# The output bias added to the residual by GpSimd instead of by a product of a row of ones on TensorE

## The chip, the cores and the metric

The kernel runs on one core of a Trainium2 chip. The metric is the device time in microseconds (us) from start to end of one execution; the median of three runs is compared.

## The reference

A batch of 32 sequences of 750 frames with 8 channels goes through one tokenizer and one layer. Cut to what matters:

```python
# tokenizer: windows of 16 frames, stride 8 -> S = 92 tokens a sequence, D = 128
h = einsum('bnk,kd->bnd', patches, W) + b
# attention, on x = layernorm(h)
xn   = x / max(norm(x) * H ** -0.5, EPS) * ln_g
act  = silu(xn @ uv_w.T + uv_b);  u, v, base = act[..., :256], act[..., 256:512], act[..., 512:]
q, k = rope(base * gamma[0] + beta[0]), rope(base * gamma[1] + beta[1])
kern = square(relu((q @ k^T + w_bias[idx]) / sqrt(128)))
out  = (u * (kern @ v)) @ o_w.T + o_b          # o_b: the output bias
h    = h + out + x
# feed-forward: layernorm(h), rounded to fp8 by one scale of the whole tensor, times a rounded weight
h    = h + ffn(layernorm(h))
```

## The kernel before

The 2944 rows of tokens (32 sequences of 92) are worked on in G = 8 groups of 4 sequences, T = 368 rows each, and a group in NT = 3 tiles of 128 rows (the last one overlaps the second). Each engine runs a program of its own, written out by hand as a software pipeline of steps k = -3 to 7, and the engines meet at semaphores. In a step an engine works on several groups at once: in step k the attention products of group k, the features (uT, vv, base) of group k+1, the first normalisation of group k+2, the tokenizer product of group k+3, and the second normalisation of group k-1. On every engine the order is that of the program.

What a group passes through, with the names of the tiles and the lines:

- TensorE: tokenizer product into `h_ps` (L425, and a product of a row of ones with the tokenizer's bias, L430), transposes of `xn` (L460), features `base`, `vv`, `uT` (L314 to L316, L443), scores (L346), kernel times values (L475), output projection (L499 and L504), transposes of `yn` (L368).
- ScalarE: `xn` (L621), the kept residual, which it writes to `h2` from `h_ps` and which raises `res_ready` (L587), the three silus (L565), relu and square of the scores (L577, L579, the second raises `kern_ready`).
- GpSimd, in a step k: `pcos` = base x cos of group k+1 (L707); the power for the second normalisation of group k-1 (L725), for which it waits for VectorE's `powin2` (L881); `psin` = swapped base x sin of group k+1 (L716), for which it waits for a DMA that swaps the halves of `base` (in the last group ScalarE computes the swapped half instead, and `psin` comes before the power); `yn` of group k-1 (L732); the power for the first normalisation of group k+3 (L745).
- VectorE, in a step k: `join` of group k-1 (L861: `h2` = bank of the output projection + `h2`), scores plus their bias for group k (`ssum`, L927), statistics and means (L868, L875, L948, L955), first halves of the rotation of q and k of group k+1 from `pcos` (L844), the offset `nmr` (L886), gates `prod` = kv x u (L836), `xnTl` (L972), the rest of the rotation from `psin` (L852).

The output projection of a group adds up seven products of the program in one PSUM bank, `so_ps`: first a product of `ones2` with the row of the bias (L499, 384 columns, `start=True`), then for each half c of the 256 features and each of three tiles a product with `wo` (L504, which the trace counts as two instructions each). The last group writes three banks instead, with one product of ones for each (L387) and its projection at L380, so that its three tiles can be joined one by one (`join_tile`, L909). `row2` and `ones2` also serve the tokenizer's bias and the bias of `vv`, and stay.

After the groups comes a tail: the largest magnitude of all of `yn`, the rounding of `yT` to fp8 values on VectorE (L1061, L1067, L1072), the products with the rounded weight on TensorE (L534), and the stores.

Of the kernel before, what the change touches and what calls it, by code (L numbers as in the profile page):

```python
# [29 lines left out]
D = 128  # L30
E = 256
GB = 4
G = SEQS // GB
# [3 lines left out]
NT = len(TILE)  # L37
# [12 lines left out]
R_B, R_OB, R_VB, NROW = 0, D, 2 * D, 2 * D + E  # L50
# [5 lines left out]
def build(nc, patches, tok_w, uv_t, o_t, ffn_w, cols, rows, bias_t, consts, out):  # L56
    ctx = ExitStack()
    with ctx:
        def sb(name, shape, dt=F32):
            return ctx.enter_context(nc.sbuf_tensor(name, shape, dt))  # L60

        def sem(name):
            return ctx.enter_context(nc.semaphore(name))
# [14 lines left out]
        rowf = sb("rowf", [1, NROW])  # L78
        row2 = sb("row2", [128, NROW], F32R)
        ones2 = sb("ones2", [128, 128], F32R)  # L80
        zeros = sb("zeros", [128, 512], BF16)

        tq = sb("tq", [128, S])
# [39 lines left out]
        h2 = sb("h2", [128, G * NT * D])  # L123
# [16 lines left out]
        h_ps, tr_ps, ring, kv_ps, so_ps = (bank[0], bank[4]), bank[1], bank[2:4], bank[5:7], bank[7]  # L140
        ffn_ps = (*ring, *kv_ps, *h_ps, tr_ps, so_ps)

        def sems(*names):
            return [sem(name) for name in names]
# [17 lines left out]
        res_ready, xn_ready, xnT_ready, silu_done, swp_silu, yT_ready, yn_rest_ready = sems(  # L162
            "res_ready", "xn_ready", "xnT_ready", "silu_done", "swp_silu", "yT_ready", "yn_rest_ready")
# [15 lines left out]
        wout_ready = sem("wout_ready")  # L179
        ffn_ready, out_ready, last_ready, out_done = sems("ffn_ready", "out_ready", "last_ready", "out_done")  # L180

        block = ctx.enter_context(nc.Block())

        class Group:
# [22 lines left out]
        def wait(eng, s, value):  # L207

            if not isinstance(value, int) or value > 0:
                eng.wait_ge(s, value)  # L210
# [10 lines left out]
        def steps(eng, step, to=G):  # L221

            for k in range(FIRST, to + 1):
                step(Group(0, k))
# [6 lines left out]
        def out_bank(j):  # L231

            return (so_ps, h_ps[0], h_ps[1])[j]
# [20 lines left out]
        def by_seq(ap):  # L254
            return ap.rearrange("p (b s) -> p b s", b=GB)

        def every_seq(ap, n=128):
            return ap.unsqueeze(1).to_broadcast([n, GB, S])


        @block.sync
        def _(sp):
            def load_x(g):
                sp.dma_start(xT[g.par][:, :], patches[:, bass.ts(g.n, T)]).then_inc(x_in[g.par], 16)

            load_x(Group(0, 0))
            sp.dma_start(wuv[:, :], uv_t).then_inc(uv_in, 16)
            sp.dma_start(con[:, :], consts).then_inc(con_in, 16)
            load_x(Group(0, 1))
            sp.dma_start(col[:, :], cols).then_inc(col_in, 16)  # L270
            sp.dma_start(biasT[:, :], bias_t).then_inc(bias_in, 16)
            sp.dma_start(wo[:, :, :], o_t.rearrange("(c p) d -> p c d", p=128)).then_inc(wo_in, 16)
            sp.dma_start(wffn[:, :], ffn_w).then_inc(ffnw_in, 16)

            def step(k):
                g = k + 3
                if g.there() and g.c >= 2:
                    wait(sp, h_ready, g.n - 1)
                    load_x(g)
                g = k + 1  # L280
                if g.there() and not g.last():


                    wait(sp, silu_done, 5 * g.n + 1)
                    for lo, hi in ((0, 64), (64, 0)):
                        sp.dma_start(bswp[g.par][lo:lo + 64, :], base[g.par][hi:hi + 64, :]).then_inc(swapped[g.par], 16)

            steps(sp, step)


            for n in range(G - 1):
                sp.wait_ge(out_ready, n + 1)
                store_tiles(sp, n)
                if n == 3:
                    store_ends(sp, 0, 4)
                if n == 5:
                    store_ends(sp, 4, 6)
            sp.wait_ge(last_ready, 1)
            store_ends(sp, 6, 8)
            sp.wait_ge(out_done, 16 * (G + 3))  # L300
# [3 lines left out]
        def _(pe):  # L304
            mm = nc.tensor.matmul
# [69 lines left out]
            def output_by_tile(g):  # L375

                prods = prod[g.par], wo

                def part(j, c):
                    return mm(out_bank(j)[:, 0:D], prods[0][:, c, TILE[j]:TILE[j] + 128], prods[1][:, c, :],  # L380
                              start=False, stop=(c == 1))

                pe.wait_ge(h2_ready, g.n)
                pe.wait_ge(kern_ready, G)
                pe.wait_ge(res_ready, G)
                for j in range(NT):
                    mm(out_bank(j)[:, 0:D], ones2[:, :], row2[:, R_OB:R_OB + D], start=True, stop=False)  # L387
                pe.wait_ge(prod_ready, 2 * g.n + 1)
                part(0, 0)
                part(1, 0)  # L390
                pe.wait_ge(prod_ready, 2 * g.n + 2)
                part(0, 1).then_inc(o_tile_ready, 1)
                part(1, 1).then_inc(o_tile_ready, 1)
                part(2, 0)
                part(2, 1).then_inc(o_tile_ready, 1)
# [8 lines left out]
            def step(k):  # L404
                g = k + 1
# [9 lines left out]
                g = k + 3  # L415
                if g.there():
# [3 lines left out]
                    to = ps[:, 0:NT * D].rearrange("p (j d) -> p j d", j=NT)  # L420
# [3 lines left out]
                    for j, t0 in enumerate(TILE):  # L424
                        mm(ps[:, j * D:(j + 1) * D], xT[g.par][:, t0:t0 + 128], wtok[:, :],  # L425
                           start=(j == 0), stop=False)
                    if g.first():
# [3 lines left out]
                       start=False, stop=True).then_inc(h_ready, 1)  # L431
# [4 lines left out]
                g = k + 1  # L436
# [14 lines left out]
                g = k + 2  # L451
# [15 lines left out]
                g = k  # L467
# [12 lines left out]
                g = k + 1  # L480
# [6 lines left out]
                g = k  # L487
# [7 lines left out]
                if g.last():  # L495
                    output_by_tile(g)
                elif g.there():
                    to = so_ps[:, 0:NT * D].rearrange("p (j d) -> p j d", j=NT)
                    mm(to, ones2[:, :], row2[:, R_OB:R_OB + D].unsqueeze(1).to_broadcast([128, NT, D]),  # L499
                       start=True, stop=False)  # L500
                    for c in range(2):
                        wait(pe, prod_ready, 2 * g.n + c + 1)
                        for j, t0 in enumerate(TILE):
                            last = mm(so_ps[:, j * D:(j + 1) * D], prod[g.par][:, c, t0:t0 + 128], wo[:, c, :],  # L504
                                      start=False, stop=(j == NT - 1 and c == 1))
                    last.then_inc(o_ready, 1)
                if k.last():
                    pe.wait_ge(h2_ready, G - 2)
# [184 lines left out]
        def _(pool):  # L693
# [9 lines left out]
            def cosines(g):  # L703
                if g.there():
                    wait(pool, silu_done, 5 * g.n + 1)
                    wait(pool, rope_ready, 2 * (g.n - 1))
                    nc.gpsimd.tensor_tensor(by_seq(pcos[g.par][:, :]), by_seq(base[g.par][:, :]),  # L707
                                            every_seq(con[:, K_COS:K_COS + S]), ALU.mult).then_inc(cos_ready, 1)
# [27 lines left out]
            def first_powers(g):  # L736

                if g.there():
# [5 lines left out]
                    else:  # L744
                        nc.gpsimd.tensor_tensor(rr1[g.par][:, :], powin1[g.par][:, :], expo[:, :], ALU.pow).then_inc(pow1_ready, 1)  # L745

            def step(k):
                cosines(k + 1)
                if (k + 1).last():
                    sines(k + 1)  # L750
                    second_powers(k + -1)
                else:
                    second_powers(k + -1)
                    sines(k + 1)
                if k.there() and not k.last():
                    second_output(k + -1)
                if k.last():
                    g = k + -1
                    pool.wait_ge(offset2_ready, g.n + 1)
                    nc.gpsimd.tensor_scalar(yn[g.par][:, 0, :], h2[:, g.n * NT * D:(g.n * NT + 1) * D],  # L760
                                            rr2[g.par][:, 0:1], nmr2[g.par][:, 0:1], ALU.mult, ALU.add).then_inc(yn_part_ready, 1)
                first_powers(k + 3)

            steps(pool, step)


        @block.vector
        def _(dve):
# [86 lines left out]
            def join(g):  # L855
                if g.there():


                    wait(dve, res_ready, g.n + 1)
                    wait(dve, o_ready, g.n + 1)  # L860
                    v.tensor_tensor(h2[:, bass.ts(g.n, NT * D)], so_ps[:, 0:NT * D], h2[:, bass.ts(g.n, NT * D)],  # L861
                                    ALU.add).then_inc(h2_ready, 1)
# [40 lines left out]

            def join_tile(j):

                dve.wait_ge(res_ready, G)
                dve.wait_ge(o_tile_ready, j + 1)
                tile = h2[:, ((G - 1) * NT + j) * D:((G - 1) * NT + j + 1) * D]
                v.tensor_tensor(tile, out_bank(j)[:, 0:D], tile, ALU.add).then_inc(tile_joined if j < NT - 1 else h2_ready, 1)  # L909
# [232 lines left out]
```

## Time and profile before

| | |
|---|---|
| runs shown (us) | 103.0, 104.37, 103.47; median 103.47 |
| profiled execution | 102.75 us, span 101.0 us |
| granted TensorE clock, mean | 0.995 |
| TensorE busy | 91.2 us of 101.0 (90%) |
| VectorE busy | 82.4 us (82%) |
| ScalarE busy | 63.6 us (63%) |
| GpSimd busy | 45.2 us (45%) |

The span goes from the first to the last instruction of the profiled execution; its own time lies 1.75 us above the span. In the rows, PE is TensorE, PEld its weight loads, DVE VectorE, ACT ScalarE, POOL GpSimd and SP SyncE. Durations of instructions overlap a little on an engine, since one starts before the record of the one before it has ended.

### The profile page before, as it was taken

How to read it: one execution, taken by the hardware profiler on the slowest of the kernel's cores; microseconds unless marked ns; L12 is line 12 of the kernel's file. 1: busy time of each engine (PE TensorE's matmuls, PEld its weight loads, DVE VectorE, ACT ScalarE, POOL GpSimd, SP SyncE). 2: the span in 40 equal slices, each digit the busy share in tenths (PEclk: the TensorE clock that was granted, in tenths of full speed). 3: DMA queues.
4: the chain of work that ended last, by engine and by line, in shares of the span. 5: the costliest groups of instructions: out<-in, count | busy, mean ns of one | idle time of the engine just before them, and what ended most of it. 6: DMA issues, size and time to landing. Idle time of an engine off the chain costs nothing. (4 is left out here: it accounts for less than half of the span.)

```text
span 101.0 us, 2064 instructions
## 1 busy us (share of the span) xinstructions
PE 91.2 (90%) x676; PEld 81.4 (81%) x676; DVE 82.4 (82%) x299; ACT 63.6 (63%) x148; POOL 45.2 (45%) x59
## 2 busy tenths in 40 slices
PE   5963997999999999999999999999999999947870
PEld 2541696999999999999999999999899986546650
DVE  4599468669789969987996999579999988799950
ACT  3504689694883978597397859968836325535530
POOL 1085437436169438916953891890717043000000
PEclk9999999999999999999999999999999999999998
DMA  2950023050050014005101100300000000003485
GB/s 61 317 161 0 0 57 92 10 148 1 0 123 27 0 47 112 0 0 120 36 3 37 38 0 0 75 6 0 3 0 0 6 0 3 0 0 104 129 230 134
DMA packets 6492, 5.25 MB, mean 52 GB/s; under 512 B 849, under 2 KB 6353, under 8 KB 6482
## 3 DMA queue, kind: packets, MB, share of 16 engines
q1 hardware_dynamic: 6064, 4.93, 18.4%
q10 hardware_dynamic: 418, 0.20, 0.7%
q8 instruction: 5, 0.08, 0.3%
q14 instruction: 5, 0.04, 0.1%
HBM read 2.30 MB, written 1.51 MB: 38 GB/s over the span
## 5 line engine op out<-in xcount | busy, mean ns | idle before, releaser
L707 POOL TENSOR_TENSOR pcos<-base,con 128x368 f32<-128x368 f32 x8 | 7.8, 973 | 17.5 <-ACT base L565 17.5
L475 PE MATMUL bank<-kern,vv 92*128 92x92 f32 x128 | 15.6, 275 | 0.0
L475 PEld LDWEIGHTS bank<-kern,vv 92*128 92x128 f32 x128 | 14.9, 192 | 0.4 <-issue 0.2
L565 ACT ACTIVATE uT<-bank,col 128x368 f32<-128x368 f32 x16 | 8.2, 563 | 8.4 <-PE bank L316 8.4
L725 POOL TENSOR_TENSOR rr<-powin,expo 128x3 f32<-128x3 f32 x8 | 7.2, 902 | 10.0 <-DVE powin L881 9.9
L621 ACT ACTIVATE xn<-bank,nmrx,rxg 128x128 f32<-128x128 f32 x24 | 9.2, 458 | 3.6 <-DVE nmrx L942 3.6
L504 PE MATMUL bank<-wo,prod 128*128 128x128 f32 x84 | 10.5, 275 | 0.0
L504 PEld LDWEIGHTS bank<-wo,prod 128*128 128x128 f32 x84 | 10.3, 191 | 0.0
L836 DVE SCALAR_TENSOR_TENSOR prod<-bank,uT 128x368 f32<-128x368 f32 x16 | 8.4, 532 | 1.8 <-PE bank L475 1.8
L732 POOL TENSOR_SCALAR yn<-h,rr,nmr 128x128 f32<-128x128 f32 x18 | 9.3, 531 | 1.1 <-DVE nmr L886 0.6
L745 POOL TENSOR_TENSOR rr<-powin,expo 128x6 f32<-128x6 f32 x7 | 9.2, 1319 | 1.2 <-DVE powin L966 1.2
L716 POOL TENSOR_TENSOR psin<-bswp,con 128x368 f32<-128x368 f32 x8 | 8.0, 994 | 3.8 <-DMA bswp<-base 3.8
L587 ACT ACTIVATE h<-bank,nmra,ra 128x128 f32<-128x128 f32 x24 | 9.2, 462 | 0.0
L314 PE MATMUL bank<-xnTh,wuvh 128*128 128x368 f32 x24 | 9.2, 383 | 0.0
L316 PE MATMUL bank<-wuvl,xnTh 128*92 128x256 f32 x32 | 9.0, 280 | 0.0
L425 PEld LDWEIGHTS bank<-wtok,xT 128*128 128x128 f32 x48 | 6.5, 202 | 3.0 <-DMA xT<-patches 1.0
L314 PE MATMUL bank<-wuvh,xnTh 128*92 128x256 f32 x32 | 9.0, 280 | 0.0
L315 PE MATMUL bank<-wuvh,xnTl 128*92 128x256 f32 x32 | 9.0, 280 | 0.0
L565 ACT ACTIVATE vv<-bank 92x512 f32<-92x512 f32 x16 | 8.6, 580 | 0.4 <-PE bank L316 0.3
L534 PE MATMUL bank<-wout,yq 128*128 128x128 f32 x48 | 6.7, 285 | 2.4 <-DVE yq L1072 2.3
L534 PEld LDWEIGHTS bank<-wout,yq 128*128 128x128 f32 x48 | 5.7, 191 | 3.8 <-DVE yq L1072 1.9
L425 PE MATMUL bank<-wtok,xT 128*128 128x128 f32 x48 | 7.4, 293 | 1.4 <-DMA xT<-patches 0.8
(122 smaller groups left out, 235.9 us busy)
## 6 DMA issues: line engine op xcount, KB each, us to landing
xT<-patches SPq DMA_DIRECT2D x8, 184.0 KB, 2.6
bswp<-base SPq DMA_DIRECT2D x14, 92.0 KB, 2.1
out<-h SPq DMA_DIRECT2D x7, 128.0 KB, 1.9
wuv<-uv_t SPq DMA_DIRECT2D x1, 320.0 KB, 3.1
out<-h SPq DMA_DIRECT2D x1, 224.0 KB, 2.6
out<-h SPq DMA_DIRECT2D x2, 112.0 KB, 2.3
con<-consts SPq DMA_DIRECT2D x1, 156.0 KB, 3.6
wo<-o_t SPq DMA_DIRECT2D x1, 128.0 KB, 3.3
```

The lines of the kernel that those rows point to most:

```text
L314: mm(to, w[0], x[0], start=first, stop=False)
L315: mm(to, w[1], x[0], start=False, stop=False)
L316: return mm(to, w[0], x[1], start=False, stop=last)
L425: mm(ps[:, j * D:(j + 1) * D], xT[g.par][:, t0:t0 + 128], wtok[:, :], start=(j == 0), stop=False)
L475: last = mm(per_batch(kv_ps[c], b), vv[g.par][:, b, c * 128:(c + 1) * 128], per_batch(kern[g.par], b), start=True, stop=True)
L504: last = mm(so_ps[:, j * D:(j + 1) * D], prod[g.par][:, c, t0:t0 + 128], wo[:, c, :], start=False, stop=(j == NT - 1 and c == 1))
L534: return mm(bank_[:, lo:lo + D], yq[q][:, t0:t0 + 128], wout[:, :], start=False, stop=stop)
L565: run(to, src, ACT.Silu, **kw).then_inc(silu_done, 1)
L587: last = run(h2[:, bass.ds(g.n * (NT * D) + j * D, D)], h_ps[g.par][:, j * D:(j + 1) * D], ACT.Identity, scale=ra1[g.par][:, j:j + 1], bia ...
L621: last = run(xn[g.par][:, j, :], h_ps[g.par][:, j * D:(j + 1) * D], ACT.Identity, scale=rxg[:, j:j + 1], bias=nmrx[:, j:j + 1])
L732: last = nc.gpsimd.tensor_scalar(yn[g.par][:, j, :], h2[:, (g.n * NT + j) * D:(g.n * NT + j + 1) * D], rr2[g.par][:, j:j + 1], nmr2[g.par] ...
L745: nc.gpsimd.tensor_tensor(rr1[g.par][:, :], powin1[g.par][:, :], expo[:, :], ALU.pow).then_inc(pow1_ready, 1)
```

## The change

The three products of ones (L387) and the seven (L499) go. The first product with `wo` then opens the accumulation in each bank. The bias is loaded by a new DMA into a tile `ob`, the same row on all 128 partitions, and GpSimd adds it to the kept residual in `h2`, in place, in one instruction of 128 x 384 for each group. It does so in step k for group k+1, right behind `pcos` of that group. VectorE's join waits for GpSimd's new semaphore instead of ScalarE's.

```diff
+        ob = sb("ob", [128, D])
...
+            sp.dma_start(ob[:, :], rows[:, D:2 * D].to_broadcast([128, D])).then_inc(ob_in, 16)
...  # TensorE, the last group
-                              start=False, stop=(c == 1))
+                              start=(c == 0), stop=(c == 1))
...
-                for j in range(NT):
-                    mm(out_bank(j)[:, 0:D], ones2[:, :], row2[:, R_OB:R_OB + D], start=True, stop=False)
...  # TensorE, the other groups
-                    to = so_ps[:, 0:NT * D].rearrange("p (j d) -> p j d", j=NT)
-                    mm(to, ones2[:, :], row2[:, R_OB:R_OB + D].unsqueeze(1).to_broadcast([128, NT, D]),
-                       start=True, stop=False)
...
-                                      start=False, stop=(j == NT - 1 and c == 1))
+                                      start=(j == 0 and c == 0), stop=(j == NT - 1 and c == 1))
...  # GpSimd
+            def biased_residual(g):
+
+                if g.there():
+                    if g.first():
+                        pool.wait_ge(ob_in, 16)
+                    wait(pool, res_ready, g.n + 1)
+                    rows_of = h2[:, bass.ts(g.n, NT * D)].rearrange("p (j d) -> p j d", j=NT)
+                    nc.gpsimd.tensor_tensor(rows_of, rows_of, ob[:, :].unsqueeze(1).to_broadcast([128, NT, D]),
+                                            ALU.add).then_inc(resb_ready, 1)
+
             def step(k):
                 cosines(k + 1)
+                biased_residual(k + 1)
...  # VectorE, join and join_tile
-                    wait(dve, res_ready, g.n + 1)
+                    wait(dve, resb_ready, g.n + 1)
...
-                dve.wait_ge(res_ready, G)
+                dve.wait_ge(resb_ready, G)
```

## Rows read from the trace of the kernel before

**Rows 1.** The page: TensorE's busy time, and its granted clock in 40 slices.

```profile
PE 91.2 (90%) x676; PEld 81.4 (81%) x676; DVE 82.4 (82%) x299; ACT 63.6 (63%) x148; POOL 45.2 (45%) x59
...
PEclk9999999999999999999999999999999999999998
```

**Rows 2.** Busy time by stretches, the third; stretch, its length, then each engine.

```profile
42.60:51.30 8.70, 8.70 (x74) 8.45 (x73) 7.83 (x32) 6.62 (x16) 5.49 (x8) 1.00 0.18 46
```

**Rows 3.** Line L499 alone: duration in ns (min/median/max), first and last start.

```profile
L499 PE MATMUL bank<-row,ones x7: 333/333/336, 24.4 to 76.8; 128*128 128x384 f32 x7
```

**Rows 4.** Timeline of TensorE, group 3: start, duration, instruction.

```profile
50.67 0.34 PE L499 MATMUL bank<-row,ones 128*128 128x384 f32 x1
50.84 1.50 PE L504 MATMUL bank<-wo,prod 128*128 128x128 f32 x12
```

**Rows 5.** Groups of GpSimd by line and shape.

```profile
L707 POOL TENSOR_TENSOR pcos<-base,con 128x368 f32<-128x368 f32 x8 | 7.8, 973 | 17.5 <-ACT base L565 17.5
```

**Rows 6.** Timeline of all engines, one step in the middle of the kernel.

```profile
45.02 0.96 POOL L707 TENSOR_TENSOR pcos<-base,con 128x368 f32<-128x368 f32 x1 [2.10 <-ACT base L565]
...
45.93 0.54 DVE L927 TENSOR_TENSOR ssum<-bank,biasT 92x368 f32<-92x368 f32 x1 [0.83 <-PE bank L346]
...
46.72 0.17 DVE L881 TENSOR_SCALAR powin<-mv 128x3 f32<-128x3 f32 x1
...
46.97 0.85 POOL L725 TENSOR_TENSOR rr<-powin,expo 128x3 f32<-128x3 f32 x1 [0.98 <-DVE powin L881]
...
47.40 0.58 DVE L844 SCALAR_TENSOR_TENSOR qT<-pcos,col,tq 128x368 f32<-128x368 f32 x1
```

**Rows 7.** Timeline of all engines near the start: VectorE beside a GpSimd operation.

```profile
5.16 1.53 POOL L700 TENSOR_TENSOR wuvl<-wuv,wuvh 128x640 fp32r<-128x640 f32 x1 [4.31 <-ACT wuvh L561]
...
6.23 0.49 DVE L962 TENSOR_SCALAR guard<-mv 128x3 f32<-128x3 f32 x1
...
6.63 0.15 DVE L964 TENSOR_SCALAR powin<-mv 128x3 f32<-128x3 f32 x1
```

**Rows 8.** Timeline of all engines at 62.8 us: VectorE beside another GpSimd operation.

```profile
62.79 0.98 POOL L707 TENSOR_TENSOR pcos<-base,con 128x368 f32<-128x368 f32 x1 [2.09 <-ACT base L565]
62.82 0.54 DVE L927 TENSOR_TENSOR ssum<-bank,biasT 92x368 f32<-92x368 f32 x1
```

**Rows 9.** Timeline of all engines, group 7, where the pipeline ends.

```profile
71.91 0.98 POOL L716 TENSOR_TENSOR psin<-bswp,con 128x368 f32<-128x368 f32 x1
71.98 1.30 DVE L844 SCALAR_TENSOR_TENSOR qT<-pcos,col,tq 128x368 f32<-128x368 f32 x1
...
73.21 0.59 DVE L844 SCALAR_TENSOR_TENSOR kT<-pcos,col,tk 128x368 f32<-128x368 f32 x1
...
74.24 0.59 DVE L852 SCALAR_TENSOR_TENSOR kT<-psin,col,kT 128x368 f32<-128x368 f32 x1
...
75.08 0.82 PE L346 MATMUL bank<-qT,kT 128*92 128x92 f32 x8
...
76.08 0.53 DVE L927 TENSOR_TENSOR ssum<-bank,biasT 92x368 f32<-92x368 f32 x1
...
78.27 1.92 PE L475 MATMUL bank<-kern,vv 92*128 92x92 f32 x16
...
79.41 0.54 DVE L836 SCALAR_TENSOR_TENSOR prod<-bank,uT 128x368 f32<-128x368 f32 x1 [0.16 <-PE bank L475]
```

**Rows 10.** Timeline of all engines, group 0 at the start.

```profile
14.15 0.60 DVE L844 SCALAR_TENSOR_TENSOR qT<-pcos,col,tq 128x368 f32<-128x368 f32 x1 [0.19 <-POOL pcos L707]
...
15.30 0.59 DVE L844 SCALAR_TENSOR_TENSOR kT<-pcos,col,tk 128x368 f32<-128x368 f32 x1
...
15.86 0.98 POOL L716 TENSOR_TENSOR psin<-bswp,con 128x368 f32<-128x368 f32 x1 [1.74 <-DMA bswp<-base]
...
18.83 0.15 DVE L942 SCALAR_TENSOR_TENSOR nmrx<-mv,rxg 128x3 f32<-128x3 f32 x1
...
19.30 1.15 ACT L621 ACTIVATE xn<-bank,nmrx,rxg 128x128 f32<-128x128 f32 x3
...
21.53 1.99 PE L475 MATMUL bank<-kern,vv 92*128 92x92 f32 x16
```

**Rows 11.** Timeline of TensorE, the last group's output.

```profile
80.28 0.53 PE L387 MATMUL bank<-row,ones 128*128 128x128 f32 x3
80.65 1.55 PE L380 MATMUL bank<-wo,prod 128*128 128x128 f32 x12
```

**Rows 12.** Timeline of VectorE, the last group's second gate.

```profile
80.45 0.53 DVE L836 SCALAR_TENSOR_TENSOR prod<-bank,uT 128x368 f32<-128x368 f32 x1
```

**Rows 13.** DMA issues: KB each, median us from issue to landing.

```profile
wffn<-ffn_w SPq DMA_DIRECT2D x1, 64.0 KB, 3.0
```

More of the change, by code:

```diff
@@ L180, in build @@
         ffn_ready, out_ready, last_ready, out_done = sems("ffn_ready", "out_ready", "last_ready", "out_done")
+        ob_in, resb_ready = sems("ob_in", "resb_ready")
         block = ctx.enter_context(nc.Block())
```

## The prediction

> **What bounds the kernel now.** I read the page first: TensorE is busy for 91.2 us of 101.0, and its clock is granted in full in nearly every slice, at 2.4 GHz, the higher of its two levels [rows 1]. A busy share hides short waits, so I then read the busy time by stretches: in the third, which holds one step, TensorE is busy for 8.70 of 8.70 us, VectorE for 7.83, ScalarE for 6.62, GpSimd for 5.49 [rows 2]. The timeline of that step shows where VectorE's slack lies: 0.83 us of idle time ahead of `ssum`, which waits for TensorE's scores [rows 6]. So from about 24 to 70 us TensorE's program is the bound, VectorE is close behind it, and GpSimd has some 3.2 us free in a step. In the first 20 us and from group 7 on that is different: there the groups' own chains (GpSimd, VectorE, ScalarE, TensorE) decide when TensorE may go on. These two edges are where this change has to be priced with care.
>
> **What is removed.** Seven products at L499 [rows 3]. What one is worth is not its duration of 0.33 us, which contains the fill and drain that overlap its neighbours, but the time until the next product starts: 50.84 - 50.67 = 0.17 us [rows 4]. Six of them (groups 0 to 5) are issued while TensorE is the bound: 6 x 0.17 = 1.02 us less. The first product with `wo` waits for nothing later than before: the gates of group 3 are ready ahead of it, as TensorE never stood still in that step [rows 2]. The seventh lies inside the chain of group 7 and is counted there. The three products of the last group start 80.28 and the projection follows at 80.65, 0.37 us later [rows 11]. But the third product of that projection needs the second gate, which VectorE writes from 80.45 to 80.98 [rows 12], and the first two take about 0.4 us: without the three products TensorE would reach it earlier and wait. I take nothing for them, with 0.1 us as the other end.
>
> **What is added.** One GpSimd operation of 128 x 384 with two operands from SBUF for each of 8 groups. The nearest rows are `pcos`, 973 ns for 368 columns [rows 5], and `wuvl`, 1.53 us for 640 [rows 7]: (1532 - 973) / 272 = 2.06 ns a column, so 973 + 16 x 2.06 = 1.01 us. GpSimd has the time in total. It needs no wait in practice: the kept residual of a group is written a step before GpSimd comes to it.
>
> Behind the new operation on GpSimd stand the power L725, `psin`, `yn` and the power L745. In the middle of the kernel `pcos` ends at 45.98, the power starts at 46.97, released by `powin2` of VectorE [rows 6]. The new operation fills 45.94 to 46.95, nearly the same gap. So the queue moves by at most about 0.1 us.
>
> The real cost is what the operation does to VectorE while it runs. `guard` (L962), an operation of three columns, took 0.49 us at 6.23, and ended at 6.72, right behind `wuvl` at 6.69; the like operation behind it took 0.15 [rows 7]. `qT` in group 7 took 1.30 us instead of 0.58: it was issued at 71.98 and ended 0.40 behind `psin` (72.89) [rows 6, 9]. Both operands of `qT` lie in SBUF, and it waited for GpSimd. On the other hand `ssum`, which reads one operand from PSUM and one from SBUF, ran 0.54 us wholly beside `pcos` [rows 8], as long as it took when hardly anything ran beside it [rows 6].
>
> The Trainium skill (SBUF — State Buffer, "Who interferes with whom") states that a VectorE instruction with two SBUF inputs contends with a GpSimd instruction that reads SBUF, that one with at most one such input outside the two-port modes does not, and that whichever issues first has the ports. By that page the move to GpSimd is not free although GpSimd is idle; the trace agrees in the 1.30 us of `qT` and in the 0.54 us of `ssum`. Were `ssum` held too, the sum would grow by most of 1 us in each step; by the page and by the row it does not.
>
> - Steps 1 to 4: beside the new operation VectorE has `ssum` (not held), and `powin2` at 46.72, which is held to about 46.97 instead of ending at 46.89. With `psin` some hundredths later, VectorE ends the step 0.1 to 0.2 us later. The cover is the 0.83 us ahead of `ssum`, less the 0.17 that TensorE gains. So nothing; without the cover it would be that 0.1 to 0.2 us a step.
> - The start, group 0: here VectorE takes `qT` as soon as `pcos` is done, 14.15 to 14.75 [rows 10]. The new operation is ready at that same moment on GpSimd's own queue, needing no signal, so it goes first, from about 14.1 to 15.1; `qT` ends 0.40 behind it, at 15.5, 0.74 late. `kT` followed 0.55 us after the end of `qT`, at 15.30; now it comes to 16.04, when `psin` has begun (15.86, set by a DMA). It is held to 16.84 and ends at 17.24. From there VectorE works without a pause: `xnTl` 0.45, the two halves from `psin` 0.51 each, then 1.44 us from the last of them to `nmrx`. In place of the last half's start at 17.39 I get 17.16 + 0.45 + 0.51 = 18.12, 0.73 late, and `nmrx` ends at 19.71 in place of 18.98. ScalarE's `xn` started at 19.30, so 0.32 is absorbed and 0.41 us goes on, through relu and square, to the product of kernel and values at 21.53. From there TensorE is without slack: +0.41. The ends are 0 (if `qT` gets in first) and 0.7.
> - The end, group 7: `psin` follows `pcos` immediately here (71.91), and `qT` already waits for it [rows 9]. The new operation goes in between: 71.91 to 72.92. Then `qT` and `psin` compete, and with `kT` and the two last halves they form one serial chain, longer by nearly the whole operation, 0.8 to 1.01 us; I take 0.9. The scores of group 7 stood at 75.08 with the chain's last link ending at 74.83: 0.25 us of slack at most. After that the gates and `ssum` at 76.08 stand on VectorE without a pause, 0.9 later. TensorE: 0.9 less what slack there is between 74.83 and 75.08 beyond a signal's 0.1, less the seventh slot 0.17, gives L475 some 0.6 late. VectorE: 0.9 less the idle 0.16 ahead of the gate at 79.41 gives 0.74. The later one counts, and with the overlap of records I take +0.70, ends 0.4 and 1.0. The tail behind it is a chain that moves as a whole.
>
> The new DMA stands behind the weights on SP's queue. The like one, 64 KB, lands in 3.0 us [rows 13], and is wanted only at 14 us. Nothing, or 0.1 at most for the loads behind it.
>
> **The sum.** Against the profiled execution: 102.75 - 1.02 + 0.41 + 0.70 = 102.84 us, so +0.1. The median of the runs shown is 103.47, 0.72 above that execution, and the runs lie 1.4 us apart. The forecast is 103.47 + 0.1 = 103.6 us: no change. About 2% (2.07 us) is what a measurement of this kernel can tell from no change, and TensorE's whole gain, all 1.2 us of seven slots, is below it.
>
> **The rivals.**
>
> - The holds are absorbed: `qT` slips in ahead of the new operation in both edges, or `psin` overtakes less than I think. Then 7 x 0.17 = 1.19 less: 102.3 us. For it: order of issue decides by some hundredths. Against it: in group 7 `psin` did beat `qT` after `pcos` ended [rows 9]. 0.25.
> - The slot turns into a wait: if a step is in truth paced by a loop through all engines that TensorE only just keeps up with, the 0.17 us comes back as idle time, and 0.41 + 0.70 remain: 104.6 us. Against it stand the 8.70 of 8.70 and the 0.83 us ahead of `ssum`, a wait for TensorE [rows 2, 6]. 0.13.
> - VectorE becomes the bound (the slower side). Place: from the new operation to the next `ssum`. It decides from the point where the hold in a step exceeds 0.83 - 0.17 = 0.66 us. If the full 1.01 us fell on an operation with two SBUF inputs, each of five steps would be 1.01 - 0.83 = 0.18 us longer than before, no slot would be gained, and the edges stay: 103.47 + 0.9 + 0.41 + 0.70 = 105.5 us. For it: VectorE is at 7.83 of 8.70. Against it: only `powin2` falls in the new operation's time, and `qT` at 47.40 comes after its end [rows 6]. 0.12.
>
> **How the numbers follow.** Forecast 0.50 (its own range 103.0 to 104.3), the rivals 0.25, 0.13 and 0.12. The range has to take in 102.3 and 104.6 with the bounds of the edges (0 to 0.7, 0.4 to 1.0): 102.2 to 104.9; most of the last rival is left out. Faster by over 2% needs more than all slots: 0.03. Slower by over 2% is half of the last rival and a little of the rest: 0.08. Within 2%: 0.89.
>
> **What the profile after would show.** L499 and L387 gone; eight operations of 128x384 on GpSimd of about 1.0 us, its busy time near 53 us. Steps of the middle shorter by 0.17 us with TensorE still full, and VectorE's idle time ahead of `ssum` down to about 0.5 to 0.6. `qT` of group 0 near 1.3 us, `kT` of group 0 near 1.2, L475 of group 0 at about 21.9. In group 7 an idle stretch of TensorE of 0.6 to 0.8 us ahead of the scores, which did not exist. It is wrong if `ssum` exceeds 0.54 beside the new operation, if TensorE shows waits in the middle, or if `qT` of groups 0 and 7 keeps its duration.

## The result and the profile after

The changed kernel takes 104.01 us (median of 6 runs, 103.94 to 104.6), the kernel before 102.98 us (6 runs, 102.81 to 104.37) beside it: a ratio of 1.0103, 95% interval 1.007 to 1.0137. So the change makes the kernel slower by 1%, clear of noise, though under the 2% that count as a change. The forecast, 103.6 in 102.2 to 104.9, holds the time; but it said +0.1 us, and the measured step is +1.03. The span of the profiled execution went from 101.0 to 102.2 us.

The page of the changed kernel, its lines on busy time and on clock, answers to [rows 1]:

```profile
span 102.2 us, 2059 instructions
...
PE 92.4 (90%) x666; PEld 81.1 (79%) x666; DVE 86.4 (85%) x299; ACT 63.6 (62%) x148; POOL 54.1 (53%) x67
...
PEclk9999999999999999999999999999999999999999
```

TensorE has ten instructions fewer and is "busy" for longer, since a busy share hides short waits. GpSimd is busy for 8.9 us more, of which eight additions are 8.2; the same 299 VectorE instructions take 86.4 us in place of 82.4, though none was added. The addition itself costs what was priced (1.01 us); line L752 alone, durations in ns as minimum, median and maximum, then first and last start:

```profile
L752 POOL TENSOR_TENSOR h<-h,ob x8: 1010/1019/1026, 14.1 to 72.6; 128x384 f32<-128x384 f32 x8
```

To see where the time comes in, I follow one instruction, TensorE's product of kernel and values, at its start in each group (L475 before, L476 after). Its offset to the kernel before, in us:

```
group                0      1      2      3      4      5      6      7     tail begins
before            21.53  30.13  38.98  47.86  56.75  64.83  73.25  78.27
after - before    +0.41  +0.30  +0.12  +0.16  +0.16  +0.09  +0.66  +1.17  +1.16
```

"Tail begins" is the product that spreads the largest magnitude (86.08 before). Behind it the offset stays. So there are four parts: +0.41 at the start, -0.32 from group 0 to 5, +0.57 from group 5 to 6, +0.51 from group 6 to 7.

**The start.** Timeline of all engines of the changed kernel, group 0, against [rows 10]:

```profile
14.14 1.02 POOL L752 TENSOR_TENSOR h<-h,ob 128x384 f32<-128x384 f32 x1
14.21 1.34 DVE L853 SCALAR_TENSOR_TENSOR qT<-pcos,col,tq 128x368 f32<-128x368 f32 x1 [0.18 <-POOL pcos L705]
...
15.97 0.98 POOL L714 TENSOR_TENSOR psin<-bswp,con 128x368 f32<-128x368 f32 x1 [0.81 <-DMA bswp<-base]
16.01 0.95 DVE L975 TENSOR_TENSOR powin<-mv,guard 128x3 f32<-128x3 f32 x1
16.88 0.59 DVE L853 SCALAR_TENSOR_TENSOR kT<-pcos,col,tk 128x368 f32<-128x368 f32 x1
...
19.65 1.16 ACT L619 ACTIVATE xn<-bank,nmrx,rxg 128x128 f32<-128x128 f32 x3 [0.16 <-DVE nmrx L951]
...
21.94 1.94 PE L476 MATMUL bank<-kern,vv 92*128 92x92 f32 x16
```

The addition is issued 0.07 us ahead of `qT`, and `qT` lasts 1.34 us. Then `psin` catches the small `powin`, two operands of three columns, for 0.95 us. `xn` starts at 19.65 and waits for VectorE, where before it waited for nothing.

**The middle.** Timeline around the tokenizer product (L426) in step 3:

```profile
42.98 1.16 ACT L585 ACTIVATE h<-bank,nmra,ra 128x128 f32<-128x128 f32 x3
...
43.90 0.33 PE L319 MATMUL bank<-xnTl,wuvh 128*128 128x368 f32 x1
...
44.18 0.74 PEld L426 LDWEIGHTS bank<-wtok,xT 128*128 128x128 f32 x6 [0.26 <-ACT h L585]
44.19 0.94 PE L426 MATMUL bank<-wtok,xT 128*128 128x128 f32 x6
...
45.96 1.02 POOL L752 TENSOR_TENSOR h<-h,ob 128x384 f32<-128x384 f32 x1
46.06 0.54 DVE L936 TENSOR_TENSOR ssum<-bank,biasT 92x368 f32<-92x368 f32 x1 [0.55 <-PE bank L349]
```

The same place in the kernel before:

```profile
43.19 0.81 ACT L587 ACTIVATE h<-bank,nmra,ra 128x128 f32<-128x128 f32 x2
...
44.05 0.74 PEld L425 LDWEIGHTS bank<-wtok,xT 128*128 128x128 f32 x6
44.12 0.87 PE L425 MATMUL bank<-wtok,xT 128*128 128x128 f32 x6
```

From the last product ahead of it to L426 there are 44.19 - 43.90 = 0.29 us, where such a product's slot is 0.17. The weight load waited until the kept residual (L585), which ends at 44.14, had freed the bank. Before the change the residual (its last two thirds here) ended at 44.00 and the weight load began at 44.05: the slack was some hundredths. `ssum` in this step lasts 0.54 us, wholly beside the addition, as forecast, and the idle time ahead of it is 0.55 us.

**Step 5, the addition for group 6.** The same view:

```profile
63.77 1.05 DVE L890 TENSOR_SCALAR powin<-mv 128x3 f32<-128x3 f32 x1
63.77 1.03 POOL L752 TENSOR_TENSOR h<-h,ob 128x384 f32<-128x384 f32 x1
...
64.91 1.15 POOL L723 TENSOR_TENSOR rr<-powin,expo 128x3 f32<-128x3 f32 x1
...
66.03 0.96 POOL L714 TENSOR_TENSOR psin<-bswp,con 128x368 f32<-128x368 f32 x1
66.09 0.93 DVE L895 SCALAR_TENSOR_TENSOR nmr<-mv,rr 128x3 f32<-128x3 f32 x1 [0.76 <-POOL rr L723]
66.94 0.53 DVE L845 SCALAR_TENSOR_TENSOR prod<-bank,uT 128x368 f32<-128x368 f32 x1
...
67.73 0.83 PE L502 MATMUL bank<-wo,prod 128*128 128x128 f32 x6
...
68.53 0.53 DVE L845 SCALAR_TENSOR_TENSOR prod<-bank,uT 128x368 f32<-128x368 f32 x1
...
69.12 0.94 PE L502 MATMUL bank<-wo,prod 128*128 128x128 f32 x6 [0.56 <-DVE prod L845]
```

The same instructions in the kernel before:

```profile
63.61 0.18 DVE L881 TENSOR_SCALAR powin<-mv 128x3 f32<-128x3 f32 x1
...
63.87 1.25 POOL L725 TENSOR_TENSOR rr<-powin,expo 128x3 f32<-128x3 f32 x1
...
65.15 0.16 DVE L886 SCALAR_TENSOR_TENSOR nmr<-mv,rr 128x3 f32<-128x3 f32 x1 [0.74 <-POOL rr L725]
```

In this step TensorE's scores come early (the tokenizer has no group left), so VectorE is about 0.9 us further ahead in its program: before the change `powin2` started 1.70 us behind `pcos` in step 3 [rows 6], and 63.61 - 62.79 = 0.82 us behind it here [rows 8]. Two things follow. On GpSimd the power started 0.10 us after the end of `pcos` (63.77), so there is no gap for the addition to fill: the power now stands behind it until 64.80. And `powin2`, which the power needs, meets the addition: three columns take 1.05 us, until 64.82. The power starts at 64.91, 1.04 us later than before; kernel 2 below shows that the queue alone does most of that. `nmr` behind the power meets `psin` (0.93 us), both gates are late, and TensorE stands still in the middle of the output projection.

**The end.** Group 7, against [rows 9]:

```profile
72.57 1.01 POOL L752 TENSOR_TENSOR h<-h,ob 128x384 f32<-128x384 f32 x1
72.64 1.33 DVE L853 SCALAR_TENSOR_TENSOR qT<-pcos,col,tq 128x368 f32<-128x368 f32 x1
...
73.53 1.27 POOL L714 TENSOR_TENSOR psin<-bswp,con 128x368 f32<-128x368 f32 x1
73.90 1.30 DVE L853 SCALAR_TENSOR_TENSOR kT<-pcos,col,tk 128x368 f32<-128x368 f32 x1
...
75.64 0.59 DVE L861 SCALAR_TENSOR_TENSOR kT<-psin,col,kT 128x368 f32<-128x368 f32 x1
...
76.38 0.86 PE L349 MATMUL bank<-qT,kT 128*92 128x92 f32 x8 [0.47 <-DVE kT L861]
```

`qT` waits for the addition, `psin` for `qT` (1.27 in place of 0.98), `kT` for `psin` (1.30): the two engines take turns. The last link is 1.40 us late, of which 0.66 was inherited, and TensorE waits for it.

### The profile page after: what moved, and what is told of

It reads as the page before. It is cut to its first block and busy times, and to the rows that moved or that the text cites. A ratio compares the mean times of both kernels' runs of the same rounds, so it can differ in the third digit from the quotient of the medians.

```text
span 102.2 us, 2059 instructions
## 1 busy us (share of the span) xinstructions
PE 92.4 (90%) x666; PEld 81.1 (79%) x666; DVE 86.4 (85%) x299; ACT 63.6 (62%) x148; POOL 54.1 (53%) x67
## 5 line engine op out<-in xcount | busy, mean ns | idle before, releaser
L476 PE MATMUL bank<-kern,vv 92*128 92x92 f32 x128 | 15.5, 274 | 0.0
L476 PEld LDWEIGHTS bank<-kern,vv 92*128 92x128 f32 x128 | 14.9, 192 | 0.2 <-issue 0.2
L743 POOL TENSOR_TENSOR rr<-powin,expo 128x6 f32<-128x6 f32 x7 | 9.9, 1408 | 1.3 <-DVE powin L975 1.2
L426 PEld LDWEIGHTS bank<-wtok,xT 128*128 128x128 f32 x48 | 7.3, 224 | 2.6 <-ACT h L585 1.5
L585 ACT ACTIVATE h<-bank,nmra,ra 128x128 f32<-128x128 f32 x24 | 9.2, 463 | 0.0
L426 PE MATMUL bank<-wtok,xT 128*128 128x128 f32 x48 | 8.6, 325 | 0.6 <-ACT h L585 0.5
```

What stands on the lines that cost most here:

```text
L476: last = mm(per_batch(kv_ps[c], b), vv[g.par][:, b, c * 128:(c + 1) * 128], per_batch(kern[g.par], b), start=True, stop=True)
L585: last = run(h2[:, bass.ds(g.n * (NT * D) + j * D, D)], h_ps[g.par][:, j * D:(j + 1) * D], ACT.Identity, scale=ra1[g.par][:, j:j + 1], bia ...
```

## The experiments

Eleven kernels ran. Times are medians; ratios are to runs of the kernel before on the same chip, whose medians were 102.92 to 102.94 us. Offsets of one profile include how early its loads landed: the tokenizer product of group 2, which nothing of the edits touches, stood at 12.23 us before, at 12.29 in the changed kernel, and between 12.12 and 12.55 in the others. Where that matters the offset is given from there.

**1. All additions moved.**

```diff
             def step(k):
                 cosines(k + 1)
-                biased_residual(k + 1)
...
                 first_powers(k + 3)
+                biased_residual(k + 1)
```

> The changed kernel with the bias addition of each group moved from behind pcos to the end of GpSimd's step; nothing is left out. Theory P (place): the addition costs only where it holds VectorE operations with two SBUF inputs on a chain that bounds the time, at the start (+0.41 us), in the step that adds the bias of group 6 (+0.57) and at the end (+0.5). At the end of the step it meets none of them, so these go: 104.0 - 1.5, 102.4 to 102.7 us, 0.3 to 0.6 below the kernel before. In the trace TensorE's product of kernel and values of group 0 is back at 21.5 and the idle stretch of 0.7 us in the output projection of group 5 is gone. Rival C (cost by itself): a microsecond more a group beside a VectorE that is 85% busy costs the same wherever it stands: 103.8 to 104.2 us.

Measured: 102.57 us, ratio 0.9964 (0.995 to 0.9977). The same work on the same engine is 0.36 us faster than before instead of 1% slower. The loss from group 5 to 6 is gone (offsets +0.06 and 0.00), from group 6 to 7 it turned into a gain (-0.17). The product of group 0 stood at 21.91, not at 21.5; from the tokenizer product of group 2 it lost 0.10 us in place of 0.35. So most of the addition's cost is one of place. The new place differs in two ways, which this kernel does not tell apart: the addition meets other VectorE instructions, and neither the power nor `psin` stands behind it on GpSimd.

**2. The addition alone.** The products of L499 and L387 put back into the changed kernel.

```diff
+                    mm(to, ones2[:, :], row2[:, R_OB:R_OB + D].unsqueeze(1).to_broadcast([128, NT, D]),
+                       start=True, stop=False)
```

> The changed kernel with the products of ones put back, so that the bias goes in twice (the output has the bias once too often). Theory P: the addition alone costs 0.41 at the start, about 0.6 in the step of group 6's addition, 0.5 to 0.7 at the end and nothing in the middle: 1.5 to 1.7 us above the kernel before, 104.5 to 104.7. Its rival, that the addition costs little and the gain of TensorE's slots was never there: 104.0 or less, as the changed kernel.

Measured: 104.41 us, ratio 1.014 (1.0116 to 1.0164), 0.1 under the expectation. Offsets +0.67, +0.61, +0.61, +0.61, +0.60, +0.60, then +1.28 and +1.95. Five steps in the middle with nothing lost: the cover that the prediction named there holds. Step 5 loses 0.68 us, as much as in the changed kernel and a little more, although `powin2` isn't held in it:

```profile
64.28 0.17 DVE L895 TENSOR_SCALAR powin<-mv 128x3 f32<-128x3 f32 x1
64.33 1.01 POOL L757 TENSOR_TENSOR h<-h,ob 128x384 f32<-128x384 f32 x1
64.40 1.33 DVE L858 SCALAR_TENSOR_TENSOR qT<-pcos,col,tq 128x368 f32<-128x368 f32 x1
...
65.29 1.17 POOL L728 TENSOR_TENSOR rr<-powin,expo 128x3 f32<-128x3 f32 x1
```

Here `powin2` is issued 0.05 us ahead of the addition and takes 0.17 us; the addition holds `qT` instead. The power has its input at 64.45, but starts only when the addition ends (65.34; the records overlap a little). With the 0.60 us that this kernel is late by then, it would have started at 64.47: GpSimd's own queue puts it off by 0.82 us.

**3. The removal alone.** The products left out, no addition.

```diff
-                    mm(to, ones2[:, :], row2[:, R_OB:R_OB + D].unsqueeze(1).to_broadcast([128, NT, D]),
-                       start=True, stop=False)
...
-                                      start=False, stop=(j == NT - 1 and c == 1))
+                                      start=(j == 0 and c == 0), stop=(j == NT - 1 and c == 1))
```

> The kernel before without the products of ones and without the addition, so the output lacks the output bias. As the prediction priced it (every slot of 0.17 us counts, seven of them): 1.19 below the kernel before, 101.8. Theory A (ScalarE is next): from group 2 on ScalarE's magnitudes stand ahead of the kept residual, and the tokenizer product waits for that residual with only some hundredths of slack, so the slots of groups 2 to 4 are worth 0 to 0.05 each; groups 0, 1, 5 and 6 give 0.17 each: 0.6 to 0.8 below the kernel before, 102.2 to 102.4.

Measured: 102.26 us, ratio 0.9925 (0.9907 to 0.9944): 0.67 us gained, in the range of theory A and a little over half of what the prediction took for seven slots. By the offsets the six slots of groups 0 to 5 are worth 0.56 us (+0.12 at group 0, -0.44 at group 6) in place of 1.02. Offsets of groups 2, 3 and 4 are -0.13, -0.13, -0.13: no gain in these steps, with no GpSimd addition anywhere. Against this kernel the changed one is 1.75 us longer and kernel 1, with the addition moved, 0.31 us.

**4. Moved, and ScalarE's order changed.**

```diff
-                if k.n < G - 1:
-                    magnitudes(k + -2)
                 if k.n != -1:
                     kept_residual(k + 2)
+                if k.n < G - 1:
+                    magnitudes(k + -2)
```

> As the kernel with the addition moved to the end of the step, and on ScalarE the magnitudes (yabs) go behind the kept residual instead of ahead of it; nothing is left out. Theory A: the kept residual comes 0.4 us earlier, the tokenizer product waits no more, and the slots of groups 2 to 4 count: 0.4 to 0.5 us below the kernel with the move alone, about 102.0. Rival: the wait ahead of the tokenizer product is put down to ScalarE wrongly, or another wait takes its place at once: within 0.1 of the move alone.

Measured: 102.12 us, ratio 0.9915 (0.9896 to 0.9935), 0.45 us below kernel 1. Offsets of groups 2 to 5: +0.04, -0.17, -0.38, -0.51. In the timeline of step 3 the residual (its last third here) is followed by `yabs`, and the tokenizer product follows its predecessor (43.81) after 0.18 us:

```profile
43.17 0.47 ACT L585 ACTIVATE h<-bank,nmra,ra 128x128 f32<-128x128 f32 x1
43.52 0.53 ACT L599 ACTIVATE yabs<-yT 128x368 bf16<-128x368 f32 x1
43.81 0.34 PE L319 MATMUL bank<-xnTl,wuvh 128*128 128x368 f32 x1
43.99 0.83 PE L426 MATMUL bank<-wtok,xT 128*128 128x128 f32 x6
```

**5 to 7. One group's addition moved.** In kernel 5 that of group 0, in kernel 6 that of group 6, in kernel 7 that of group 7, each to the end of its step, the others as in the changed kernel. For group 6:

```diff
-                biased_residual(k + 1)
+                if k.n != 5:
+                    biased_residual(k + 1)
...
                 first_powers(k + 3)
+                if k.n == 5:
+                    biased_residual(k + 1)
```

> The changed kernel with the addition of group 0 alone moved to the end of GpSimd's step; nothing is left out. Theory P: the loss at the start (0.35 us from the tokenizer product of group 2 to the product of kernel and values of group 0) falls to 0.1, the two later losses stay: 0.2 to 0.4 below the changed kernel, 103.6 to 103.8 us. Rival (a delay at the start is taken up later by TensorE's next waits): as the changed kernel, 104.0.

> The changed kernel with the addition of group 6 alone moved to the end of its step; nothing is left out. Theory P: powin2 is no longer held for 1.05 us, nmr not for 0.9, and the idle 0.7 us of TensorE in the output projection of group 5 goes: 0.5 to 0.65 below the changed kernel, 103.4 to 103.5 us. Rival: the step was late for the swap's DMA or for GpSimd's queue, and the loss stays: 104.0.

> The changed kernel with the addition of group 7 alone moved to the end of its step; nothing is left out. Theory P: qT of group 7 is held by psin alone again and kT by nothing, so the 0.51 us lost between the products of kernel and values of groups 6 and 7 goes and the slot of 0.17 us there counts: 0.5 to 0.7 below the changed kernel, 103.3 to 103.5 us. Rival: VectorE's own chain behind the scores of group 7 bounds the end anyway: at most 0.2 below.

Measured: group 0: 103.94 us, ratio 1.0094 (1.0081 to 1.0107). Group 6: 103.24 us, ratio 1.0028 (1.0018 to 1.0039). Group 7: 103.51 us, ratio 1.0061 (1.0048 to 1.0074). Groups 6 and 7 are worth 0.77 and 0.50 us against the 104.01 of the changed kernel (whose own interval is 0.35 us to either side), the first somewhat over what was expected; the offsets show the 0.57 of group 6 gone (+0.21, +0.15) and the 0.51 of group 7 turned to -0.17. As in kernel 1, a move takes the addition both from beside VectorE's instruction and from ahead of GpSimd's next one, so these runs name the place and not which of the two it was. Group 0 missed: 0.07 us, inside the noise. Its profile shows why it is less than hoped; the timeline of kernel 5:

```profile
18.34 1.01 POOL L752 TENSOR_TENSOR h<-h,ob 128x384 f32<-128x384 f32 x1
18.48 0.90 DVE L950 TENSOR_SCALAR rxg<-rr,col 128x3 f32<-128x3 f32 x1
19.43 0.15 DVE L954 SCALAR_TENSOR_TENSOR nmrx<-mv,rxg 128x3 f32<-128x3 f32 x1
```

In the new place the addition meets `rxg` and holds that. From the tokenizer product of group 2 the loss is 0.12 instead of 0.35 us in the profiles, but the timed runs don't confirm a gain of that size. What the start costs in time stays open between 0 and 0.35 us.

**8. Kernel 4 with group 6 one step later.**

```diff
                     second_powers(k + -1)
+                    biased_residual(k)
...
                 first_powers(k + 3)
-                biased_residual(k + 1)
+                if k.n != 5:
+                    biased_residual(k + 1)
```

> As the kernel with all additions moved and the magnitudes behind the kept residual, but the addition of group 6 one step later still, right behind the power of that step, where VectorE has only gates and scores, which read PSUM; nothing is left out. Theory P: at the end of its own step that addition held the half of the rotation that needs psin (0.87 in place of 0.59 us), which made the scores' sum of group 6 late; without it the slot of group 5 counts: 0.1 to 0.2 below that kernel, 101.9 to 102.0 us. Rival: the seven slots are used up, 102.1.

Measured: 102.3 us, ratio 0.9941 (0.9926 to 0.9955): 0.18 us above kernel 4, with intervals that overlap, and not faster as expected. The slot of group 5 did come (offsets -0.63, then -0.82, then -1.00 in group 7, against -0.50 and -0.67 in kernel 4), and was lost again before the tail (-0.57). The timeline of kernel 8 names the place:

```profile
75.33 1.01 POOL L752 TENSOR_TENSOR h<-h,ob 128x384 f32<-128x384 f32 x1
...
75.70 0.66 DVE L897 SCALAR_TENSOR_TENSOR nmr<-mv,rr 128x3 f32<-128x3 f32 x1
...
78.39 0.54 DVE L872 TENSOR_TENSOR h<-bank,h 128x384 f32<-128x384 f32 x1
78.85 0.53 DVE L847 SCALAR_TENSOR_TENSOR prod<-bank,uT 128x368 f32<-128x368 f32 x1
```

I had looked at the gates and the scores and not at `nmr`, whose two operands lie in SBUF. Held for half a microsecond, it made VectorE late for the first gate of group 7, with no idle time left ahead of it.

**9. GpSimd engaged as long, without reading.**

```diff
-                    nc.gpsimd.tensor_tensor(rows_of, rows_of, ob[:, :].unsqueeze(1).to_broadcast([128, NT, D]),
-                                            ALU.add).then_inc(resb_ready, 1)
+                    wait(pool, resb_ready, g.n - 1)
+                    nc.gpsimd.memset(fill[:, g.par, :], 0.0).then_inc(resb_ready, 1)
```

> The changed kernel with a memset of 128x1024 on GpSimd in each place of the addition, so GpSimd is as long engaged but reads nothing; the output lacks the bias. Theory P (the cost is VectorE's hold while GpSimd reads SBUF): qT of group 0 takes 0.6 us, not 1.34, kT and powin of the start are not held by it, powin2 in the step of group 6 takes 0.2, and the start's and the middle's loss vanish: 102.3 to 102.9 us if the memset takes about 1 us. Rival (the cost is the time on GpSimd's own queue ahead of psin and of the powers): the same delays as in the changed kernel, 103.8 to 104.0.

Measured: 102.77 us, ratio 0.9988 (0.9977 to 0.9999). The memset lasts 0.96 us, in the additions' places. Start and step 5 in the timeline:

```profile
14.16 0.96 POOL L753 MEMSET fill<- 128x1024 f32 x1
14.26 0.60 DVE L853 SCALAR_TENSOR_TENSOR qT<-pcos,col,tq 128x368 f32<-128x368 f32 x1 [0.18 <-POOL pcos L706]
```

```profile
63.47 0.96 POOL L753 MEMSET fill<- 128x1024 f32 x1
63.49 0.96 DVE L890 TENSOR_SCALAR powin<-mv 128x3 f32<-128x3 f32 x1
```

`qT`, with two operands from SBUF, ran beside the memset unhindered, and the start lost nothing. But `powin2`, with one operand, was held here too, for the memset's full length; I had expected 0.2 us. And GpSimd's time alone does cost: kernel 9 is 0.51 us longer than kernel 3 (102.26), which has neither addition nor memset. Of the offsets, 0.42 us of that lies in step 5 (here -0.19 to 0.00, in kernel 3 -0.21 to -0.44), where the power waits behind the memset (until 64.43) and for the held `powin2` (64.45), which only kernel 2 tells apart, and 0.18 us from group 6 to group 7 (0.00 to 0.01, in kernel 3 -0.44 to -0.61). There `psin` stands behind the memset and VectorE waits for it:

```profile
71.88 0.96 POOL L753 MEMSET fill<- 128x1024 f32 x1
...
72.79 1.13 POOL L715 TENSOR_TENSOR psin<-bswp,con 128x368 f32<-128x368 f32 x1
...
73.96 0.60 DVE L861 SCALAR_TENSOR_TENSOR qT<-psin,col,qT 128x368 f32<-128x368 f32 x1 [0.86 <-POOL psin L715]
```

So the rival was wrong as stated (103.8 to 104.0), but about 0.5 of the 1.75 us that separate the changed kernel from kernel 3 remain when GpSimd only writes; the larger rest, some 1.2 us, comes with the reads: by the offsets 0.35 at the start, 0.38 in step 5 and 0.50 from group 6 to 7. VectorE's holds are of two kinds in these traces: instructions with two inputs from SBUF wait beside the addition, which reads, and not beside the memset; the `tensor_scalar` waits beside both.

**10 and 11. ScalarE's order changed** (the edit of kernel 4) in the kernel before, and in kernel 3.

> The kernel before with one edit: ScalarE's magnitudes (yabs) behind the kept residual instead of ahead of it; nothing is left out. Theory A: with the products of ones in place TensorE is the bound by some hundredths, so an earlier kept residual is worth nothing: within 0.1 of the kernel before, 102.9. Rival: ScalarE paced the steps already: 0.3 or more below.

> The kernel before without the products of ones and without the addition (the output lacks the bias), and with the magnitudes behind the kept residual. Theory A: the slots of groups 2 to 4 count now, and all seven of 0.17 us are gained as the prediction priced them: 1.1 to 1.2 below the kernel before, 101.7 to 101.8, where the removal alone gave 0.67. Rival: a further wait stands behind ScalarE's, and it stays near 102.2.

Measured: 102.88 us, ratio 0.9999 (0.9989 to 1.0008), and 101.7 us, ratio 0.9885 (0.987 to 0.9899). The order alone is worth nothing, the removal alone 0.67 us, both 1.22 us, near the 7 x 0.17 = 1.19 of the prediction. In kernel 11 the offsets fall in every step: -0.11, -0.19, -0.36, -0.57, -0.78, -0.91, -1.08, -1.25; from group 0 to group 7 that is 1.14 us for seven slots.

## Why the prediction was right, and where it was not

The range and the class held. The sum did not: it gave +0.1 us, the measured step is +1.03, because two of its terms failed in the same direction. That the time came within 0.4 us is luck in part: the forecast stands on 103.47 us, the median of three runs, where six runs of the same kernel give 102.98; +0.1 on that would have been 103.1.

- **Six slots of 0.17 us, -1.02: failed.** The slot's size was right (kernel 11). That TensorE is the bound was right for the kernel before (kernel 10). Wrong was the step from "never idle" to "worth its full slot": the next engine stood only hundredths behind. From group 2 on ScalarE's `uT`, `yabs` and kept residual decide when the tokenizer product may write its bank. The removal alone gave 0.56 us for the six (kernel 3). In the changed kernel the first five gave 0.32, 0.29 of it in groups 0 and 1, where `yabs` is not yet issued, and the slot of group 5 gave some 0.11: step 5 loses 0.68 us with the products in place (kernel 2) and 0.57 without. This was the second rival ("the slot turns into a wait", 0.13), for three of the slots. My evidence against it, the wait ahead of `ssum`, was VectorE's slack and said nothing of ScalarE, whose idle 24% lay in other places. That this rival's step of +1.1 us is near the measured one is chance: it had all six slots lost and nothing in step 5.
- **Step 5: left out.** I priced the start, steps 1 to 4 and group 7. The addition for group 1, in step 0, was left out too and cost nothing (kernel 2: +0.67, +0.61, +0.61), though it made `qT` take 0.87 us. The one for group 6 stands in step 5, where the program differs and VectorE comes early. It cost 0.57 us net of the slot, the largest term of all. What failed is "the queue moves by at most about 0.1 us": I had read the gap between `pcos` and the power in step 3, 45.98 to 46.97, and taken it for every step. In step 5 the gap was 0.10 us, and the power moved by 1.04 us with `powin2` held (changed kernel) and by 0.82 with `powin2` free (kernel 2). [rows 8] show this very step, with `ssum` 0.03 us behind `pcos` in place of 0.91; I used them for the length of `ssum` alone.
- **Steps 1 to 4, nothing for the addition: right** (kernel 2).
- **The start, +0.41: right in place and mechanism,** 0.41 in the offset, of which 0.06 was there before the addition, so 0.35 is the addition's. `kT` was not the one held by `psin`, but `powin`, just ahead of it. How much of it shows in timed runs stays open (kernel 5).
- **The end, +0.70: mis-sized.** The rotation's chain grew by 0.74 us, not 0.9: 0.24 of it is `psin` late in GpSimd's queue (in kernel 9 the last half starts 1.23 us behind the product of group 6, before the change 0.99), the rest the holds. And it was TensorE that passed it on, not VectorE, whose way I took as the later one: the scores came 1.30 us late (75.08 to 76.38), TensorE worked without a pause from there, and less the seventh slot its product of kernel and values came 1.17 late, 0.51 more than in group 6. The TensorE wait ahead of the scores, 0.47 us, was forecast as 0.6 to 0.8.
- **The last group's three products, nothing,** and the DMA, nothing: kernel 11 is 1.25 us early at group 7 and 1.25 at the tail, with the three products between them gone, which bears out the first; the loads show no sign of the second.
- **VectorE's hold.** The Trainium skill (SBUF — State Buffer, "Who interferes with whom") states that two SBUF inputs contend with a GpSimd instruction that reads SBUF and not with one that only writes it. The traces agree, with 1.34 us of `qT` beside the addition and 0.60 beside the memset, and 0.54 us of `ssum` wholly beside the addition. That section also lists `tensor_scalar` as able to enter a mode of two ports and then to contend with GpSimd. The 1.05 us of `powin2` and the 0.96 beside a memset agree with that; which mode it ran in no trace shows. The prediction had such a hold from `guard` [rows 7] and counted it in steps 1 to 4, where it is small.

The parts together: +0.41 - 0.32 + 0.57 + 0.51 = +1.17 us at the tail, against +1.2 in the span.

## What to carry to other kernels

When an engine is never idle and something is taken off it, ask which engine delivers next and by how little it is ahead: in the steps of groups 2 to 4 the saving was worth that slack and no more until the second chain was shortened too, and one reordered ScalarE operation that alone was worth nothing nearly doubled the gain of the removal. Work moved to GpSimd is priced by two things, in every step of the program, the odd ones at both ends first: by what stands behind it on GpSimd's own queue, where a gap seen in one step need not be there in another, and by what VectorE issues in the same microsecond. The same change cost 1.0% with the addition in one place and gave 0.4% with it in another. The best kernel with the whole computation is kernel 4, 102.12 us, 0.85% under the one before.

## What the runs showed of the hardware

- In kernel 9 a `tensor_scalar` of three columns took 0.96 us beside a memset that reads nothing (the one place where the two met; 0.17 is usual), while a rotation of 368 columns with two operands from SBUF ran beside the same kind of memset in its usual 0.60 us.
- Between two GpSimd instructions that follow each other at once, a waiting VectorE instruction gets in: in group 7 `qT` ended before `psin`, which then took 1.27 us in place of 0.98.
- Which of two instructions was held turned on hundredths here: `powin2` took 0.17 us when it was issued 0.05 us ahead of the addition (kernel 2), and 1.05 us when both were recorded at 63.77 (changed kernel).
